# Third layer of a four-layer graph network: masks by tile, low halves on two engines, the leaky step on ScalarE, four row buffers

**Profiler page.** The page is one execution under the profiler, slowest core; times in us unless marked ns, Lnnn a source line. Parts: engine busy times, 40 slices in busy tenths (PEclk is TensorE's granted clock), DMA queues, the critical chain, the costliest instruction groups (busy, mean ns, idle before and its releaser), DMA issues. The chain is left out here.

```text
span 1150.4 us, 21120 instructions
## 1 busy us (share of the span) xinstructions
PE 892.7 (78%) x6054; PEld 692.6 (60%) x6084; DVE 891.2 (77%) x2636; ACT 763.9 (66%) x1683; POOL 693.0 (60%) x996
## 2 busy tenths in 40 slices
PE   2588888888888888477777749898989898667775
PEld 1365555555555555256666637676777777556665
DVE  2678888888888887478888438889898987679993
ACT  1577777777777778187777437656666654288884
POOL 1346666666666668566565368676767674134543
PEclk9988888889888889689999869999999999789998
DMA  6544334444443420243232022121212120001111
GB/s 150 106 100 96 85 84 90 88 88 90 88 89 84 89 64 10 39 72 56 41 53 37 1 37 38 19 38 19 38 19 38 19 38 1 0 10 38 29 38 37
DMA packets 61506, 62.03 MB, mean 54 GB/s; under 512 B 7632, under 2 KB 48592, under 8 KB 61264
## 3 DMA queue, kind: packets, MB, share of 16 engines
q0 software_dynamic: 25344, 25.17, 15.3%
q1 hardware_dynamic: 36048, 35.52, 12.1%
HBM read 56.46 MB, written 4.19 MB: 53 GB/s over the span
## 5 line engine op out<-in xcount | busy, mean ns | idle before, releaser
L232 POOL TENSOR_SCALAR att_prob<-att_prob,att_rtotal 128x512 f32<-128x512 f32 x256 | 173.6, 696 | 112.1 <-DVE att_rtotal L300 112.1
L394 ACT ACTIVATE att_prob<-att_score,att_low 128x512 f32<-128x512 f32 x256 | 183.7, 720 | 72.7 <-DVE att_low L285 72.7
L285 DVE CUSTOM_DVE_ANT_0 att_score<-att_psS,att_away 128x512 f32<-128x512 f32 x256 | 170.1, 682 | 44.3 <-PE att_psS L479 26.7
L1034 DVE COPY_PREDICATED kinds_chosen<-kinds_is_kind,kinds_psS 128x256 f32<-128x256 uint16 x384 | 135.3, 439 | 37.9 <-PE kinds_psS L1159 36.4
L492 PE MATMUL att_psT<-all_kept,att_prob 128*128 128x128 f32 x1024 | 149.9, 291 | 16.5 <-ACT att_probT L401 14.0
L492 PEld LDWEIGHTS att_psT<-all_kept,att_prob 128*128 128x128 f32 x1024 | 126.7, 150 | 52.4 <-issue 34.5
L401 ACT ACTIVATE att_probT<-att_psT 128x512 f32<-128x512 f32 x192 | 111.2, 587 | 27.8 <-PE att_psO L506 16.3
L1157 PE MATMUL kinds_psS<-kinds_hhi,kinds_ahi 128*128 128x512 f32 x256 | 116.2, 454 | 3.2 <-DVE kinds_not_first L1066 1.7
L479 PE MATMUL att_psS<-att_ks,att_qs 96*128 96x512 f32 x256 | 95.1, 485 | 11.2 <-DMA att_ks<-att_klo 8.6
L1159 PE MATMUL kinds_psS<-kinds_hhi,kinds_alo 128*128 128x512 f32 x256 | 100.8, 394 | 0.0
L1158 PE MATMUL kinds_psS<-kinds_hlo,kinds_ahi 128*128 128x512 f32 x256 | 100.1, 391 | 0.0
(11 more groups left out here) (131 smaller groups left out, 2180.8 us busy)
## 6 DMA issues: line engine op xcount, KB each, us to landing
att_adj<-in_adj POOLq DMA_DIRECT2D x16, 512.0 KB, 5.7
att_qs<-att_qhi SPq DMA_DIRECT2D x128, 64.0 KB, 2.0
att_ks<-att_khi SPq DMA_DIRECT2D x128, 64.0 KB, 2.0
gat_adj<-in_adj POOLq DMA_DIRECT2D x16, 512.0 KB, 5.6
kinds_adj<-in_adj POOLq DMA_DIRECT2D x16, 512.0 KB, 5.6
all_x<-in_x SPq DMA_DIRECT2D x16, 256.0 KB, 3.0
att_qs<-att_qlo SPq DMA_DIRECT2D x64, 64.0 KB, 2.0
att_ks<-att_klo SPq DMA_DIRECT2D x64, 64.0 KB, 2.0
```

The lines of the kernel that those rows point to most:

```text
L232: nc.gpsimd.tensor_scalar(pr, pr, rtotal[:, nt, hd:hd + 1], 1.0, ALU.mult, ALU.mult).then_inc(s["prob_ready"], 1)
L285: nc.vector.tensor_tensor_reduce(score[:, hd, :], psS[:, hd, :], away[:, b.par, nt * NODES:(nt + 1) * NODES], 1.0, FAR, ALU.add, ALU.min, ...
L394: nc.scalar.activation(prob[:, nt, hd, :], score[:, hd, :], ACT.Exp, bias=low[:, hd:hd + 1], scale=-1.0, accum_out=total[:, nt, hd:hd + 1] ...
L1034: nc.vector.copy_predicated(chosen[:, t % 2, halves[i]], is_kind[:, kind - 2, cols[i]], psS[:, kind - 1, halves[i]]).then_inc(s["score_tak ...
```

**Timings so far.**

- median of 3 runs: 1150.01 us (1149.28 to 1151.44)
- profiled execution's own time, span in the trace: 1152.19 us, 1150.4 us
- mean granted TensorE clock: 0.925 of full speed
- third layer, first to last VectorE row: 671.92 us to 994.62 us
- busy in the span: TensorE, VectorE, ScalarE, GpSimd: 892.7, 891.2, 763.9, 693.0 us
- granted clock 700 to 950 us: 1.00 in every stretch asked for

**Task.**

```python
h = jnp.maximum(_layernorm(x, axis=-1), 0.0)
...
def _leaky(x):
    return jnp.where(x >= 0, x, 0.2 * x)
def e_of(a):
    return _leaky(jnp.einsum('bid,bjd->bij', h * a[:, 0], h))
e0, e1, e2, e3 = (e_of(a0), e_of(a1), e_of(a2), e_of(a3))
alpha = jnp.where(adj == 1, e0, neg_inf)
alpha = jnp.where(adj == 2, e1, alpha)
alpha = jnp.where(adj == 3, e2, alpha)
alpha = jnp.where(adj == 4, e3, alpha)
alpha = jax.nn.sigmoid(alpha)
out = jnp.einsum('bij,bjd->bid', alpha, h) + bias      # x = x + out
```

**Modification.** The leaky step leaves VectorE and becomes a Prelu on ScalarE in front of the sigmoid. The low halves of kinds 3 and 4 leave GpSimd (two instructions each) and become one VectorE instruction each. The three kind masks of a batch are written per tile of 512 columns instead of 2048 at once, and some of them stand ahead of `choose` of tile 3. The normed rows go straight to one of four buffers, so the copy from `h_new` to `h` is gone. The orders of work within a step change on TensorE, VectorE and ScalarE: on ScalarE `gates` of tile 0 now stands ahead of `take_first` of tile 1, and the rows of the next batch follow `gates` of tile 3 directly.

```diff
@@ -941,25 +941,20 @@
     KINDS = 4
...
-        h_new = k.sb("h_new", [P, ROW])
-        h = k.sb("h", [P, 2, ROW])
+        h = k.sb("h", [P, 4, ROW])
...
         chosen = k.sb("chosen", [P, 2, NODES])
-        leaky = k.sb("leaky", [P, 2, NODES])
         alpha = k.sb("alpha", [P, 2, TILES, NODES])
...
                 if b1:
                     pool.wait_ge(s["hT_ready"], b1.n + 1)
                     pool.wait_ge(s["hhi_ready"], b1.n + 1)
+                    if b1.n >= 2:
+                        pool.wait_ge(s["score_psum"], 16 * (b1.n - 1))
...
-                    for kd in range(KINDS):
-                        u = 4 * b1.n + kd
-                        read = (u)
-                        if due(read):
-                            pool.wait_ge(s["alo_ready"], read)
+                    for kd in range(KINDS // 2):
+                        u = 2 * b1.n + kd
+                        if u >= 1:
+                            pool.wait_ge(s["alo_pool"], u)
                         nc.gpsimd.tensor_scalar(haT[:], hT[:], w["a"][:, kd:kd + 1], 1.0, ALU.mult,
                                                 ALU.mult).then_inc(s["haT_ready"], 1)
                         pool.wait_ge(s["haT_ready"], u + 1)
-                        pool.wait_ge(s["ahi_ready"], u + 1)
+                        pool.wait_ge(s["ahi_ready"], 4 * b1.n + kd + 1)
                         nc.gpsimd.tensor_tensor(alo[:, b1.par, kd, :], haT[:],
                                                 ahi[:, b1.par, kd, :].bitcast(F32),
-                                                ALU.subtract).then_inc(s["alo_ready"], 1)
...
         @block.vector
         def _(dve):
             def choose(b, t):
...
+                            dve.wait_ge(s["score_psum"], 4 * u + kind)
                         if kind == 2:
-                            dve.wait_ge(s["first_taken"], first)
+                            dve.wait_ge(s["kinds_ready"], u + 1)
+                            dve.wait_ge(s["first_taken"], u + 1)
                         else:
...
-                dve.wait_ge(s["score_taken"], 6 * u + 6)
-                if due(u - 1):
-                    dve.wait_ge(s["alpha_ready"], u - 1)
-                nc.vector.scalar_tensor_tensor(out=leaky[:, t % 2, :], in0=chosen[:, t % 2, :], scalar=SLOPE,
-                                               in1=chosen[:, t % 2, :], op0=ALU.mult,
-                                               op1=ALU.max).then_inc(s["leaky_ready"], 1)
+            def first_mask(b):
+                dve.wait_ge(s["adjT_ready"], 4 * b.n + 4)
+                if b.n >= 2:
+                    dve.wait_ge(s["score_psum"], 16 * (b.n - 1))
+                nc.vector.tensor_scalar(not_first[:, b.par, :], codes[:, b.n * TILES * NODES:(b.n + 1) * TILES * NODES],
+                                        1.0, -BIG, ALU.not_equal, ALU.mult).then_inc(s["not_first_ready"], 1)
+            def kind_masks(b, t):
+                first = (b.n * TILES + t) * NODES
+                if b.n >= 1:
+                    dve.wait_ge(s["score_taken"], 24 * (b.n - 1) + 6 * (t + 1))
+                for kind in range(2, KINDS + 1):
+                    last = nc.vector.tensor_scalar(is_kind[:, kind - 2, t * NODES:(t + 1) * NODES],
+                                                   codes[:, first:first + NODES], float(kind), None, ALU.is_equal)
+                last.then_inc(s["kinds_ready"], 1)
+            def low_scaled(b, kinds):
+                dve.wait_ge(s["hT_ready"], b.n + 1)
+                if b.n >= 2:
+                    dve.wait_ge(s["score_psum"], 16 * (b.n - 1))
+                for kd in kinds:
+                    dve.wait_ge(s["ahi_ready"], 4 * b.n + kd + 1)
+                    nc.vector.scalar_tensor_tensor(out=alo[:, b.par, kd, :], in0=hT[:], scalar=w["a"][:, kd:kd + 1],
+                                                   in1=ahi[:, b.par, kd, :].bitcast(F32), op0=ALU.mult,
+                                                   op1=ALU.subtract).then_inc(s["alo_dve"], 1)
+            def update(b):
+                dve.wait_ge(s["pv_done"], b.n + 1)
+                dve.wait_ge(s["xb_ready"], b.n + 1)
+                nc.vector.tensor_tensor(x_rows(X, b), psO[:], xb[:], ALU.add).then_inc(s["x_updated"], 1)
             def step(found):
-                b0, b1, b2, b3, b4 = found
-                if b2:
-                    dve.wait_ge(s["kinds_ready"], b2.n + 1)
+                b0, b1, b2, b3 = found
                 if b0:
-                    norm.on_dve(nc, dve, x_tiles(X, b0), b0)
-                if b2:
+                    norm.moments_of(nc, dve, x_tiles(X, b0), b0)
+                if b2:
+                    kind_masks(b2, 3)
                     choose(b2, 0)
+                if b0:
+                    norm.aggregates(nc, dve, b0)
                 if b2:
                     choose(b2, 1)
-                if b3:
-                    dve.wait_ge(s["pv_done"], b3.n + 1)
-                    dve.wait_ge(s["xb_ready"], b3.n + 1)
-                    nc.vector.tensor_tensor(x_rows(X, b3), psO[:], xb[:], ALU.add).then_inc(s["x_updated"], 1)
+                if b1:
+                    low_scaled(b1, (2,))
+                if b3:
+                    update(b3)
                 if b2:
                     choose(b2, 2)
+                if b1:
+                    low_scaled(b1, (3,))
+                    first_mask(b1)
+                    kind_masks(b1, 0)
+                    kind_masks(b1, 1)
+                if b2:
                     choose(b2, 3)
                 if b1:
-                    code = codes[:, bass.ds(b1.n * (TILES * NODES), TILES * NODES)]
-                    dve.wait_ge(s["adjT_ready"], 4 * b1.n + 4)
-                    if due(16 * (b1.n - 1)):
-                        dve.wait_ge(s["score_psum"], 16 * (b1.n - 1))
-                    nc.vector.tensor_scalar(not_first[:, b1.par, :], code, 1.0, -BIG, ALU.not_equal,
-                                            ALU.mult).then_inc(s["not_first_ready"], 1)
-                    for kind in range(2, KINDS + 1):
-                        last = nc.vector.tensor_scalar(is_kind[:, kind - 2, :], code, float(kind), None, ALU.is_equal)
-                    last.then_inc(s["kinds_ready"], 1)
-            over_steps(dve, step, 5)
+                    kind_masks(b1, 2)
+            over_steps(dve, step, LAGS)
...
                 nc.scalar.activation(chosen[:, t % 2, :], psS[:, 0, :], ACT.Copy).then_inc(s["first_taken"], 1)
             def gates(b, t):
-                act.wait_ge(s["leaky_ready"], 4 * b.n + t + 1)
-                if due(b.n - 1):
+                u = 4 * b.n + t
+                act.wait_ge(s["score_taken"], 6 * u + 6)
+                if b.n >= 2:
                     act.wait_ge(s["pv_done"], b.n - 1)
-                nc.scalar.activation(alpha[:, b.par, t, :], leaky[:, t % 2, :], ACT.Sigmoid
+                nc.scalar.activation(alpha[:, b.par, t, :], chosen[:, t % 2, :], ACT.Prelu, alpha=SLOPE
+                                     ).then_inc(s["leaky_ready"], 1)
+                act.wait_ge(s["leaky_ready"], u + 1)
+                nc.scalar.activation(alpha[:, b.par, t, :], alpha[:, b.par, t, :], ACT.Sigmoid
                                      ).then_inc(s["alpha_ready"], 1)
...
+            def rows_of(b):
+                act.wait_ge(s["hT_psum"], b.n + 1)
+                if b.n >= 1:
+                    act.wait_ge(s["haT_ready"], 2 * b.n)
+                    act.wait_ge(s["alo_dve"], 2 * b.n)
+                nc.scalar.activation(hT[:], psH[:], ACT.Copy).then_inc(s["hT_ready"], 1)
+                if b.n >= 2:
+                    act.wait_ge(s["score_psum"], 16 * (b.n - 1))
+                nc.scalar.activation(hhi[:, b.par, :], psH[:], ACT.Copy).then_inc(s["hhi_ready"], 1)
+            def scaled_rows(b, kinds):
+                for kd in kinds:
+                    nc.scalar.activation(ahi[:, b.par, kd, :], psH[:], ACT.Copy, scale=w["a"][:, kd:kd + 1]
+                                         ).then_inc(s["ahi_ready"], 1)
             def step(found):
-                b0, b1, b2, b3, b4 = found
+                b0, b1, b2, _ = found
+                if b1:
+                    rows_of(b1)
                 if b2:
                     take_first(b2, 0)
                 if b1:
-                    act.wait_ge(s["hT_psum"], b1.n + 1)
-                    if due(4 * b1.n):
-                        act.wait_ge(s["haT_ready"], 4 * b1.n)
-                    nc.scalar.activation(hT[:], psH[:], ACT.Copy).then_inc(s["hT_ready"], 1)
-                    if due(16 * (b1.n - 1)):
-                        act.wait_ge(s["score_psum"], 16 * (b1.n - 1))
-                    nc.scalar.activation(hhi[:, b1.par, :], psH[:], ACT.Copy).then_inc(s["hhi_ready"], 1)
-                    for kd in range(KINDS):
-                        nc.scalar.activation(ahi[:, b1.par, kd, :], psH[:], ACT.Copy, scale=w["a"][:, kd:kd + 1]
```

(117 more changed lines are left out.)

9 lines of the change are left out of this document (4 added, 5 removed).

**Effect.** Run time stayed within half a per cent, up by 0.34%.

The changed kernel takes 1154.88 us (median of 8 runs, 1150.58 to 1157.04) against 1151.35 us for the kernel before on the same chips (8 runs, 1149.28 to 1152.42): a ratio of 1.0034 with a 95% interval of 1.0022 to 1.0045. It is slower by a third of a per cent; the forecast was 1146 us, faster. The profiled execution took 1154.74 us.

What follows compares the result with a forecast made beforehand. The third layer's loop over VectorE (about 10.6 us) and ScalarE (8.1 us) was taken to bound the step: 18.7 us, 0.25 less than 18.93, about 4 us over 15 steps. Predicted 1146 us, range 1129 to 1160.

Steps and rivals of the forecast that it cites:

- The step is a loop that runs from tile 1 to tile 3 on VectorE and back over ScalarE: Third layer: no busy engine sets the step; the loop over VectorE and ScalarE falls from 18.93 to 18.7 us.
- The way back: ScalarE from tile 3's Prelu to tile 1's first copy, with copies, scaled rows, codes and tile 0's gates: 8.1 us.
- the forecast's lower case: Third layer: if ScalarE finds the slack for tile 0's gates, the loop falls towards 17.7 us, the time to about 1132 us.
- The stretch on VectorE takes 10.6 us: VectorE from choosing tile 1 to the end of tile 3: choosings, two low halves, update, first mask, six kind masks, gaps.
- gaps: Pauses between VectorE's instructions from choosing tile 1 to the end of tile 3, included in the about 10.6 us.
- the other side's case: Both low halves on VectorE take 1.56 us beside GpSimd's subtractions: loop 20.4 us, about 1172 us; chance of slower 0.32.
- Less work on VectorE, partly slack: VectorE in the step: work is removed, the leaky step at 0.69 to 1.56 us each, but that time was partly slack.
- Four more passes on ScalarE per step on the path: ScalarE in the third layer's loop: the change adds four passes per step on the path, counted against the gain.
- 15 equal steps: Third layer: each step 0.25 us shorter than 18.93 us, over 15 steps about 4 us gained.

**Why the prediction was wrong.**

The forecast was 1146 us and faster; measured were 1154.88 us against 1151.35, slower. The main cause: the change puts a low half (what rounding leaves over of the scaled rows), the first-kind mask and six kind masks on VectorE between choosing tiles 2 and 3, in the loop that sets the step, and GpSimd's instructions hold the first two of these up. The step grew from 18.93 to 19.47 us. The first-kind mask takes 1.78 us beside GpSimd's bias sum and 0.68 us without it. With only that sum moved to another place in GpSimd's order, the kernel took 1140.32 us and a step 18.39 us. With the kind masks of tiles 0 and 1 alone moved out of the loop, behind tile 3, it took 1141.04 us and a step 18.43 us. Either edit turns the loss into a gain.

Point by point:

- *The step is a loop that runs from tile 1 to tile 3 on VectorE and back over ScalarE.* Right. The way back was put at 8.1 us and measured 7.9. Its last part is double, though: behind ScalarE's copies of codes TensorE turns the next codes and makes two kinds of tile 1, and is done at the same time as ScalarE's own first copy of tile 1 (887.87 and 887.91 us in the trace). With that copy put ahead of the gates of tile 0 the time stayed at 1154.93 us, so the forecast's lower case, a loop of 17.7 us and 1132 us if ScalarE finds slack for these gates, could not come by that way.
- *The stretch on VectorE takes 10.6 us.* This is the step that failed: the sum put the time for which GpSimd holds VectorE up at nothing. The second low half was priced at 0.69 us and took 1.38, the mask was priced at 0.68 and took 1.78, 1.8 us more for the two; the stretch took 11.6 us. It is only 1.0 us longer than forecast because another term was off the other way: 0.2 us were added for gaps, where the records overlap by 0.6 us in all. The forecast had blocking only as the other side's case (a loop of 20.4 us, 1172 us) and only for the low halves, though the rows before showed a 0.69 us leaky step lasting 1.56; one of the two was held up, by 0.69 us, and the mask, which it left out, by 1.10 us.
- *When GpSimd's instructions come.* The forecast left this out. The change puts the norm's aggregates, for which GpSimd's row of work waits (9.16 us idle ahead of it), behind the choosing of tile 0. With them ahead of it again, as in the kernel before, the mask took 0.68 us, the second low half 0.73 us, and the kernel 1137.41 us.
- *Less work on VectorE, partly slack.* Right, and the slack is the point: the kind masks of tiles 0 and 1, moved behind tile 3 where VectorE waits, gave 1141.04 us with the same work.
- *Four more passes on ScalarE per step on the path.* As a price, misleading. Only two of the four Prelus stand on the way back, those of tiles 3 and 0 (0.63 and 0.69 us), and the gates of tile 0 could go behind tile 1's first copy without a change in time. The kernel before with the Prelu alone took 1140.81 us, faster than either; the changed kernel without the Prelu took 1185.28 us.
- *The other parts.* The shared low halves are needed in this order: with all of them on GpSimd the kernel took 1185.53 us, as six masks then took 3.85 us in place of 1.29. The four row buffers, the masks by tile and TensorE's new order of turns were not tried alone; the kernel before with only the Prelu, an earlier norm and the first-kind mask ahead of tile 3 took 1126.16 us without any of them.

The step grew by 0.5 us while the layer grew only by 3.7 us, where the forecast had taken 15 equal steps. Between updates of x ten steps in the middle grew, by 6.0 us together. The last two were shorter after the change, 16.10 and 11.36 us against 17.45 and 12.39. The way to the first update was 1.2 us longer, and the first three steps behind it 1.2 us shorter together. Which part of the change made these so was not tried.

Two small edits to the changed kernel bring out what it was able to give. With the aggregates ahead of tile 0 (so that GpSimd is done sooner) and the kind masks of tiles 0 and 1 behind tile 3, it took 1121.96 us, 2.5% less than the kernel before (0.9754, 0.9739 to 0.9769), and TensorE was busy for the whole of the 40 us from 740 to 780 us (35.89 us in the changed kernel). That TensorE then sets the pace rests on this and on ScalarE's order making no difference there (1119.61 us, intervals overlapping, the same step).

**What to carry to other kernels.**

In a software pipeline, write down the loop that closes the step, and price each instruction in it beside what the neighbour engine does at that moment. An instruction moved off a busy engine gains only if it leaves the loop; one that is moved into a gap of the loop is free, and the same one inside the loop costs nearly its whole length (1.04 us of a step for kind masks of about 1.2 us). Look also for ties: where two ways close the loop with equal length, cutting one shows nothing, as with the order of ScalarE here; and a wait taken away often uncovers the next one close behind, as with the Prelu alone.

**What the runs showed of the hardware.**

- Blocking between GpSimd and VectorE goes both ways and passes down a chain: GpSimd's bias sum took 1.75 us behind VectorE's low half (1.29 us with nobody in its way), and VectorE's mask behind it 1.78 us in place of 0.68. A record's length then holds the wait, and the trace names no releaser for it.
- Three masks of 512 columns take 0.68 us where three of 2048 took 1.88 us: a quarter of the columns costs more than a third of the time.
- With all low halves on GpSimd, TensorE stood idle for about 3 us ahead of tile 0's second kind in each step (3.40 us in the row shown). Behind that wait matmuls of 512 columns went from 0.39 to 0.63 us, and the granted clock of a stretch of 40 us was 0.91, so part of it ran at the lower level of 1.2 GHz and the rest at 2.4 GHz. Steps between updates of x, 20.8 us where stretches had 1.00 (700 to 780 us), were 21.7 to 22.6 us where they had 0.91 to 0.95 (780 to 940 us).
- Prelu and sigmoid alternate on ScalarE without a table load between them; the layer has one, of 1.28 us, as in the kernel before.
